# Expert results scattered to their tokens tile by tile, and attention's indirect transfers issued singly

**Profile.** How to read it: one execution, slowest core, us unless ns; L and a number is a source line. 1 busy time by engine, 2 the same in 40 slices (tenths; PEclk the granted TensorE clock), 3 DMA queues, 4 the chain that set the end, 5 groups by cost and what they waited for, 6 DMA issues and landing times.

```text
span 1688.4 us, 32433 instructions
## 1 busy us (share of the span) xinstructions
PE 1553.6 (92%) x10304; PEld 1421.9 (84%) x10304; DVE 1034.9 (61%) x3520; ACT 774.8 (46%) x2213; POOL 555.8 (33%) x828
## 2 busy tenths in 40 slices
PE   5499999999999999999999999999999999889991
PEld 5489988888889888888988888888889898778991
DVE  6766765665655656555655655565555556668884
ACT  1345554554444444444444444444444455445551
POOL 2766102322333332332333233223323322301265
PEclk9999999999999999999999999999999999989996
DMA  6394441000000000000000000000000011125475
GB/s 243 110 306 129 144 141 70 14 1 1 13 14 20 7 26 1 26 13 13 14 14 19 8 20 18 16 4 23 14 14 14 28 46 30 59 85 162 149 241 162
DMA packets 71564, 102.65 MB, mean 61 GB/s; under 512 B 9324, under 2 KB 59116, under 8 KB 71404
## 3 DMA queue, kind: packets, MB, share of 16 engines
q1 hardware_dynamic: 39532, 48.14, 9.1%
q0 software_dynamic: 12288, 33.57, 6.2%
q10 hardware_dynamic: 19584, 18.88, 3.2%
HBM read 58.48 MB, written 42.07 MB: 60 GB/s over the span
## 4 chain that ended last, share of the span: by engine, by line
PE 72%; DVE 13%; POOL 5%; issue 4%; ACT 4%; DMA 1%; DVEq 0%; SPq 0%; POOLq 0%; ACTq 0%
PE bank L446 16%; PE bank L448 15%; PE bank L447 15%; PE bank L607 6%; PE bank L614 5%; PE bank L625 5%; PE bank L606 3%; PE bank L626 2%; POOL hi_plain L1419 2%; POOL area L1432 2%; ACT area L833 2%; PE bank L492 2%; PE bank L522 2%; PE bank L469 1%; PE bank L459 1%
## 5 line engine op out<-in xcount | busy, mean ns | idle before, releaser
L1432 POOL TENSOR_TENSOR area<-area,rsum 128x128 f32<-128x128 f32 (+1 forms) x512 | 248.4, 505 | 812.5 <-DVE rsum L1259 812.4
L723 ACT ACTIVATE area<-bank 128x512 f32<-128x512 f32 (+1 forms) x528 | 282.3, 538 | 405.5 <-PE bank L448 207.8
L833 ACT ACTIVATE area<-area,nmax 128x128 f32<-128x128 f32 (+1 forms) x512 | 228.3, 447 | 304.8 <-DVE nmax L1253 304.5
L446 PE MATMUL bank<-wall_hi,xhi 128*128 128x256 f32 (+2 forms) x1088 | 355.3, 327 | 6.0 <-DVE xlo L1139 5.5
L1265 DVE COPY area<-bank 128x384 f32<-128x384 f32 x256 | 142.5, 557 | 321.8 <-PE bank L614 321.5
L448 PE MATMUL bank<-wall_hi,xlo 128*128 128x256 f32 (+2 forms) x1088 | 319.8, 294 | 0.0
L447 PE MATMUL bank<-wall_lo,xhi 128*128 128x256 f32 (+2 forms) x1088 | 319.3, 293 | 0.0
L1253 DVE CUSTOM_DVE_ANT_0 area<-bank,causal 128x128 f32<-128x128 f32 (+1 forms) x512 | 163.1, 355 | 123.3 <-PE bank L607 120.0
L446 PE MATMUL bank<-xhi,wall_hi 128*128 128x512 f32 x512 | 212.9, 416 | 7.8 <-DVE xlo L1236 7.8
L446 PEld LDWEIGHTS bank<-wall_hi,xhi 128*128 128x128 f32 (+1 forms) x1088 | 206.8, 190 | 15.0 <-issue 13.1
L447 PEld LDWEIGHTS bank<-wall_lo,xhi 128*128 128x128 f32 (+1 forms) x1088 | 208.3, 191 | 0.2
(11 more groups left out here) (164 smaller groups left out, 2835.6 us busy)
## 6 DMA issues: line engine op xcount, KB each, us to landing
y_rows<-area ACTq DMA_DIRECT2D x72, 256.0 KB, 2.9
lo_plain<-ffn_w_dram SPq DMA_DIRECT2D x16, 608.0 KB, 6.8
area<-x_slots SPq DMA_DIRECT2D x72, 128.0 KB
lo_plain<-x_slots SPq DMA_DIRECT2D x72, 128.0 KB
resid<-x_dram SPq DMA_DIRECT2D x8, 512.0 KB, 7.0
lo_plain<-qk_w_dram SPq DMA_DIRECT2D x8, 512.0 KB, 6.3
out_dram<-resid SPq DMA_DIRECT2D x8, 512.0 KB, 3.3
lo_plain<-vo_w_dram SPq DMA_DIRECT2D x7, 512.0 KB, 7.0
```

What stands on the lines that cost most here:

```text
L446: mm(out_, a_hi, b_hi, start=start, stop=False, **kw)
L723: copy = lambda o, i: nc.scalar.activation(o, i, ACT.Copy)
L833: nc.scalar.activation(prob[b][:, cs], prob[b][:, cs], ACT.Exp, bias=nmax[:, b, i:i + 1], scale=-1.0, accum_out=psum_e[:, b, i:i + 1]).the ...
L1432: p.tensor_tensor(prob[b][:, cs], prob[b][:, cs], rsum[:, b, i:i + 1].to_broadcast([P, w]), ALU.mult).then_inc(norm_done, 1)
```

**Old kernel.**

- time, median of 3 runs: 1694.25 us (1692.7 to 1697.7)
- profiled execution: 1690.45 us, span 1688.4 us
- PE busy: 1553.6 us, 92% of the span
- DVE busy: 1034.9 us, 61%
- ACT busy: 774.8 us, 46%
- POOL busy: 555.8 us, 33%
- mean granted clock of PE: 0.985 of full

**Computes.**

```python
def reference(x, W_K, W_Q, W_V, W_O, gate_up, down, router_w):
    x = x + 0.5 * ffn(layernorm(x), gate_up, down, router_w)
    x = x + attn(layernorm(x), W_K, W_Q, W_V, W_O)
    x = x + 0.5 * ffn(layernorm(x), gate_up, down, router_w)
    return x

def ffn(x, gate_up, down, router_w):
    h = x.reshape(-1, 256)                      # 4096 tokens
    probs = softmax(h @ router_w.T)             # 8 experts
    vals, idx = top_k(probs, 2)
    vals = vals / vals.sum(-1, keepdims=True)
    # out[token] = sum over its two experts of
    #   weight * (silu(gate) * up) @ down.T,  gate, up = split(h @ gate_up.T)

def attn(x, W_K, W_Q, W_V, W_O):
    scores = q @ k.T                            # causal mask, / sqrt(128), softmax
    return (attn @ v) @ W_O.T
```

**Patch.** In the second stage each scattered row is 258 wide: behind its 256 values stands its place in `y_tokens`, a plain block of 4096 rows for each of the two choices. Each tile's result is scattered to those places by POOL as soon as ACT has copied it; padding rows go to a place of their own in a trash region. The sums load plain blocks of `y_tokens`, issued by SP, and the search for rows and the gathers of that stage are gone. A result buffer `y_sb` is reused after its scatter has landed. The last group's scatters are issued between the results' scatters from tile 11 on. In attention, POOL issues one gather or scatter after each half head, and at a group's start PE does the first query projection behind the previous heads' work.

```diff
-ADD_AT = 50
-OUT_AT = 58
+ADD_AT = 49
+TOKENS_AT = (47, 48, 56, 60, 64, 68)
+OUT_AT = (57, 61, 65, 69)
...
+ROW = D + 2
+TRASH = 8 * P
+GATHER_HEADS = (3, 4, 6, 7)
...
 # sync
             def load_rows(f, i, row):
...
-                sp.dma_start(xin[f][i % UNROLL], x_slots[bass.ds(row, P), :]).then_inc(s_xin[i % UNROLL], 16)
+                if f == 1 and i >= UNROLL:
+                    sp.wait_ge(target_done, i - UNROLL + 1)
+                sp.dma_start(xin[f][i % UNROLL], (x_slots, x_carry)[f][bass.ds(row, P), :]).then_inc(s_xin[i % UNROLL], 16)
+
+            def load_tokens(g):
+                tokens_stored(sp, enough(g))
+                if g >= 2:
+                    sp.wait_ge(add_step, 2 * TILES * (G + g - 1))
+                for c in range(2):
+                    r0 = TRASH + c * B * S + g * GT
+                    sp.dma_start(got_tokens[g % 2][c], y_tokens[r0:r0 + GT, :].rearrange("(t p) d -> p t d", p=P)).then_inc(s_got_tail[g % 2][c], 16)
...
             ffn_tiles(1)
-            for g in range((MT - 1 - OUT_AT) // 5 + 1, G):
-                store_out(g)
+            for g in range(len(OUT_AT), G):
+                store_out(g - 0)
+                if g + 2 < G and g + 2 >= len(TOKENS_AT):
+                    load_tokens(g + 2)
...
 # tensor
             def head(H, h, new=True, prev=True, prev2=True):
-                if new:
+                if new and h > 0:
                     project(q_done, q_ps, 0, h, q_out, H)
                 if prev:
                     scores(H - 1, 1)
                 if prev2:
                     project_out(H - 2, hpp, 0)
+                if new and h == 0:
+                    project(q_done, q_ps, 0, h, q_out, H)
...
-                    pe.wait_ge(xlo_done, KT * (a + 2))
                     head(H, 0)
...
 # scalar
             def result(f, i, u):
                 act.wait_ge(down_done, n + 1)
-                if not early(n, UNROLL) and u % 2 == 0:
-                    act.wait_ge(s_y[u // 2], 16 * (n // UNROLL))
+                if f == 0 and i >= UNROLL and u % 2 == 0:
+                    act.wait_ge(s_y[u // 2], 16 * (i // UNROLL))
+                if f == 1 and i >= UNROLL:
+                    act.wait_ge(s_tokens[u], 16 * (i // UNROLL))
                 copy(y_sb[u], dn_ps[u % 2][:, 0:D]).then_inc(y_done, 1)
...
 # vector
+            def target_of(i, u):
+
+                v.tensor_scalar(target[:, i % 8:i % 8 + 1], xin[1][u][:, D:D + 1], trash[:, i % 8:i % 8 + 1], None, ALU.max).then_inc(target_done, 1)
...
-                if 20 <= i < 20 + 3 * G and i % 3 == 2:
-                    rows_find(1, (i - 20) // 3)
-                if 20 <= i < 20 + 3 * G and i % 3 == 0:
-                    rows_out(1, (i - 20) // 3)
...
-                    if f == 1 and i >= ADD_AT and (i - ADD_AT) % 5 < 4:
-                        add_tile((i - ADD_AT) // 5, (i - ADD_AT) % 5)
+                    if f == 1 and i >= ADD_AT:
+                        add_tile((i - ADD_AT) // TILES, (i - ADD_AT) % TILES)
...
+            def add_last():
+
+                for c in range(2):
+                    dve.wait_ge(s_got_tail[1][c], 16 * (G // 2))
+                    dve.wait_ge(add_step, 2 * TILES * (2 * G - 1) + TILES * c)
+                    passed()
+                    for t in range(TILES):
+                        add_rows(G - 1, t, c, got_tokens[1][c][:, t, :])
...
 # gpsimd
+            def gather_one(g, t, c):
+
+                if t % 2 == 0 and c == 0:
+                    pool.wait_ge(add_step, 4 * (2 * g + t // 2))
+                    pool.sem_inc(pool_passed, 1)
+                at = g * TILES + t
+                p.indirect_dma_start(got_at[2 * (t % 2) + c], None, y_rows[0:MT * P, :],
+                                     bass.IndirectOffsetOnAxis(ap=row_u[:, c, at:at + 1], axis=0)).then_inc(s_got, 16)
+
+            def scatter_one(r, t, t0, c):
+                g = r - RB
+                if t == 0:
+                    if c == 0:
+                        pool.wait_ge(trash_done, 3)
+                        if g > 0:
+                            pool.wait_ge(*scattered(r))
+                    else:
+                        pool.wait_ge(*half_scattered(r))
+                    pool.sem_inc(pool_passed, 1)
+                    p.tensor_scalar(carried, trash[:, 0:TILES].unsqueeze(2).to_broadcast([P, TILES, 2]),
+                                    float(TRASH + c * B * S + g * GT), None, ALU.add).then_inc(carried_done, 1)
+                    pool.wait_ge(carried_done, 2 * g + c + 1)
+                p.indirect_dma_start(x_carry, bass.IndirectOffsetOnAxis(ap=slot_u[:, c, t0 + t:t0 + t + 1], axis=0),
+                                     xn_carry[t], None).then_inc(s_scatter[scatter_part(r)], 16)
+
+            def tokens_out(i):
+
+                u = i % UNROLL
+                pool.wait_ge(y_done, MT + i + 1)
+                pool.wait_ge(target_done, i + 1)
+                p.indirect_dma_start(y_tokens, bass.IndirectOffsetOnAxis(ap=target[:, i % 8:i % 8 + 1], axis=0),
+                                     y_sb[u], None).then_inc(s_tokens[u], 16)
...
             def attention_group(a, sums, route):
                 for h in range(2, NH):
-                    head(a * NH + h)
-                    if route:
...
-                        if h >= NH - TILES:
-                            scatter(r, (h - (NH - TILES),), (a - 1) * TILES, xn_at)
+                    H = a * NH + h
+                    for c in range(2):
+                        normalise(H - 1 + c, 1 - c)
+                        if sums and h in GATHER_HEADS:
+                            if h == GATHER_HEADS[0] and c == 0:
+                                pool.wait_ge(rows_step, 5 * (a + 2))
+                            gather_one(a + 1, GATHER_HEADS.index(h), c)
+                        if route and h >= NH - TILES:
+                            if h == NH - TILES and c == 0:
+                                routed(RB + a - 1, TILES)
+                            j = 2 * (h - (NH - TILES)) + c
+                            scatter_one(RB + a - 1, j % TILES, (a - 1) * TILES, j // TILES)
...
-            routed(RB + G - 1, TILES)
-            scatter(RB + G - 1, range(TILES), ALLT - TILES, xn_at)
-            for g in range(G):
-                pool.wait_ge(rows_step, 5 * (G + g + 1))
-                stored(pool, 1, enough(g))
...
-                gather(g, range(TILES), got_tail[g % 2], s_got_tail[g % 2])
+            for i in range(MT):
+                if 11 <= i < 11 + 2 * TILES:
+                    if i == 11:
+                        routed(RB + G - 1, TILES)
+                    scatter_one(RB + G - 1, (i - 11) % TILES, ALLT - TILES, (i - 11) // TILES)
+                tokens_out(i)
```

More of the change, by code:

```diff
@@ L76 @@
 WALL_COLS = QK_COLS + FFN_COLS
+ROW = D + 2
+PLANE_COLS = WALL_COLS + 2 * TILES
+TRASH = 8 * P
 FFN_AT = (QK_COLS, 0)
@@ L114, in need_steps @@
 def need_steps(f, ph):
-    return (10, 6)[ph] + len(NEED_LEVELS[f][ph])
+    return (10, 6)[ph] - f + len(NEED_LEVELS[f][ph])
 def list_steps(f, ph):
-    return need_steps(f, ph) + prefix_steps(f, ph) + (16, 13)[ph]
+    return need_steps(f, ph) + prefix_steps(f, ph) + (16, 13)[ph] - 3 * f
 def list_at(f, ph):
@@ L165, in macaron @@
         x_slots = nc.dram_tensor("x_slots", (SPARE + P, D), F32, kind="Internal").ap()
+        x_carry = nc.dram_tensor("x_carry", (SPARE + P, ROW), F32, kind="Internal").ap()
+        y_tokens = nc.dram_tensor("y_tokens", (TRASH + TOPK * B * S, D), F32, kind="Internal").ap()
         y_rows = nc.dram_tensor("y_rows", (MT * P, D), F32, kind="Internal").ap()
         resid = sb("resid", [P, G * GC], F32)
-        with nc.sbuf_tensor("hi_plain", [P, WALL_COLS], F32) as hi_plain:
+        with nc.sbuf_tensor("hi_plain", [P, PLANE_COLS], F32) as hi_plain:
             pass
-        wall_hi = sb("wall_hi", [P, WALL_COLS], F32R)
-        with nc.sbuf_tensor("lo_plain", [P, WALL_COLS], F32) as lo_plain:
+        wall_hi = sb("wall_hi", [P, PLANE_COLS], F32R)
+        with nc.sbuf_tensor("lo_plain", [P, PLANE_COLS], F32) as lo_plain:
             pass
-        wall_lo = sb("wall_lo", [P, WALL_COLS], F32R)
+        wall_lo = sb("wall_lo", [P, PLANE_COLS], F32R)
         wall, plain = (wall_hi, wall_lo), (hi_plain, lo_plain)
@@ L184, in macaron @@
         causal = sb("causal", [P, 2 * P], F32)
+        zero_row = causal[:, 0:ROW // 2].unsqueeze(1).to_broadcast([P, 2, ROW // 2])
         zeros = causal[:, 0:P].unsqueeze(1).to_broadcast([P, D // P, P])
@@ L212, in macaron @@
         tab_end = sb("tab_end", [P, E], I32)
+        trash = sb("trash", [P, 8], F32)
+        target = sb("target", [P, 8], U32)
         nmax = sb("nmax", [P, 2, 2], F32)
@@ L221, in macaron @@
         area = sb("area", [P, 4224], F32)
-        spans_at = [a.rearrange("p (i j) -> p i j", i=3) for a in (spans_first[:], plain[0][:, SPARE_AT:SPARE_AT + 3 * (E * spans(1) + 1)])]
```

(101 more changed lines are left out.)

7 lines of the change are left out of this document (3 added, 4 removed).

**Forecast.** PE, waiting for POOL's probabilities, was taken to bound attention, and POOL's indirect gathers the tail behind the second stage's last tile. 13 + 3 + 19 - 2 = 33 us gained gave 1661 us, range 1650 to 1673.

**Effect.** New time over old: 0.988, so faster.

The changed kernel takes 1673.6 us, median of 4 runs (1672.5 to 1676.9), against 1695.45 us for the kernel before in the same comparison (1692.7 to 1697.7): a ratio of 0.988, 95% interval 0.9861 to 0.9899. That is 22 us faster; 33 were forecast, and 1673.6 lies just above the range. The profiled execution took 1672.47 us with a span of 1670.3 us.

A forecast was written before the change was run, and what follows sets the result against it.

The forecast's parts named there:

- Attention, forecast 16 us: In attention: 13 us back from PE's waits for POOL's probabilities, plus 3 us from moving the first projection.
- POOL's shorter hold-ups: In attention: single transfers hold POOL at most 1.25 us, not up to 5; 13 of PE's 19.6 us waits come back.
- the moved projection: At attention's group starts: moving the first projection brings back 3 of the 5.3 us PE waits for xlo.
- The tail, forecast 19 us: Behind the second expert stage's last tile: the last two groups' 16 gathers go; end at 1669 instead of 1688.4.
- the sum: Tail chain: last needed result 1653.5, scatter landed 1657, two block loads 1661, eight adds (4.2 us) 1665, store 1669.
- The stage's pace, forecast 2 us lost: Second stage: POOL's eight extra scatters from tile 11 and denser adds from tile 49 together cost about 2 us.
- The way to the other side: Second stage: scatters land late, every fourth tile's result waits for its buffer; 58 us over 72 tiles, 1719 us; slower 0.04.

**Why the forecast of 33 us became 22.**

**Outcome and cause.** The kernel got 1.2% faster (1673.6 against 1695.45 us). The gain is attention's: with the attention part alone on the kernel before the time was 1676.8 us, 17 us less, and with the gathers put back in fours in the changed kernel it was 1695.2 us, no faster than before. The rewrite of the second stage netted only about 3 us, hardly more than the spread of the runs: it shortened the tail (from the last tile's row transpose to the end) from 40.9 to 22.1 us and lengthened the stretch of its 72 tiles (first to last row transpose) from 162.7 to 179.2 us.

**Attention, forecast 16 us: right in sum by luck, wrong in its terms.** The first row transpose of the second stage is 15.8 us earlier. The forecast took 13 us from POOL's shorter hold-ups and 3 us from the moved projection. For the first the direction was right. A run of four gathers kept POOL from the probabilities, and PE stood 2.56 us; with one gather between two half heads it stood 1.21 us. PE's timeline of the kernel before and of the changed one at the same place:

```profile
442.69 0.55 PE L614 MATMUL bank<-ident,area 128*128 128x128 f32 x3 [2.56 <-POOL area L1432]
```

```profile
438.95 0.55 PE L660 MATMUL bank<-ident,area 128*128 128x128 f32 x3 [1.21 <-POOL area L1536]
```

But the term was too small: with the projection put back ahead in the changed kernel, the first row transpose came at 1463.2 us, 21.5 us earlier than in the kernel before. A part of this is an edit that the forecast did not name: the second half of each group's adds stands one head later, away from DVE's routing work. With gathers in fours in both kernels, heads 4 to 8 of a group took 39.9 us before and 38.8 us with the adds moved, so this gave about 1.1 us a group; no run had it alone. Putting the gathers back in fours in the changed kernel cost 21.6 us, though PE's listed waits for POOL grew by only 7.9 us. Some of the rest is the clock: behind the long wait the granted clock fell to half in six groups, for about 3.4 us each, once in the kernel before and never in the changed one. By the groups of the kernel before with and without such a spell (40.00 against at most 39.31 us for the first four heads) that is roughly 0.9 us each, an estimate of 5 us in all. What is left beyond that was not told apart.

**The moved projection, forecast 3 us gained: wrong in sign.** The 5.3 us of waits for the tokens' split went, and 9.6 us of waits for the split of the previous heads' output came. In the changed kernel with the projection ahead the wait for the tokens' split is only 1.8 us, so the move had that much to win there. PE needs work to do while DVE makes that split, and the projection had been that work. With the projection ahead again the changed kernel took 1665.5 us, 8.1 us less.

**The tail, forecast 19 us: right in size.** From the last tile's split to the end it took 35.0 us before and 15.9 us after. The 16 indirect gathers at 1.25 us each are gone, and one 4.01 us block load, the adds and the store are left. One link was another: the sum let the last load wait for the last scatter to land, 3.6 us behind the split, while the chain has DVE's adds of an earlier group ahead of it, 4.9 us; the adds behind it took 3.6 us where the sum had 4.2.

**The stage's pace, forecast 2 us lost: this step failed, by 14.5 us.** I priced POOL's extra scatters and DVE's denser adds, and took the block loads only at the end, where nothing else runs. In the middle they share the DMA engines with the row loads of the next tiles, and these had lost their head start: SP now issues a row load only when DVE has read the places out of the buffer's previous rows, 3.3 us ahead of the transposes where it had been about 8 us. The forecast priced neither. The gathers before brought the same 1 MB per group, but paced by POOL at 1.25 us for 128 rows. A window of the kernel before while POOL gathers, with PE busy throughout:

```profile
1604.00:1608.00 4.00, 4.00 (x33) 3.95 (x31) 3.36 (x11) 2.51 (x8) 3.09 (x4) 1.00 0.83 225
```

The plain loads ask for 1 MB at once. The DMA engines are then full for some 4 us (share 1.02), the next row loads land late, and PE waited 12.0 us for rows where it had waited none for them, 9.4 us of it beside the bursts. A row load in a burst took 5.60 us to land: more than the 3.3 us it now has, less than the 8 us it had. PE's waits also brought the clock down: it was busy about half of 5 us, and the granted clock then fell to half for 6.6 us, and later again for 3.2 us, while it was full in this stretch in the kernel before. At most half of these 9.8 us, 4.9 us, is what that cost, by estimate. With the waits that is up to 14.3 of the 15.5 us by which the last 24 tiles were slower (68.6 against 53.1 us). Three runs show that the bursts are needed for it. With the loads in ACT's queue nothing changed (1675.7 us). With a quarter of their bytes it took 1660.4 us. With all the bytes, spread over the tiles, 1663.2 us, 10.4 us less. In the last two the clock stayed full over these tiles. The small costs that the forecast did name came to less than its 2 us at the 48th tile, where the two kernels are within 1 us of each other. By tile 27 the changed kernel had fallen 3.0 us behind, with the scatters and its first waits for rows in that part, and it won 2.0 us back by tile 47, where the search for rows had gone.

**The way to the other side**, results waiting for their buffers because scatters land late, hardly occurred: ACT waited 2.0 us in all for them, in two waits.

**What stays open.** No run kept the bursts and gave the row loads their 8 us back, so how much of the loss an earlier issue alone would remove is not shown. With a quarter of the bytes the last 24 tiles still took 56.8 us against 53.1 before. DVE's adds in every tile where it had been four of five are the likely reason: in the changed kernel's chain DVE stands without a break between the row loads, 2.43 us a tile, where the chain of the kernel before runs over PE, with transposes 2.12 us apart. No run had the adds alone. These are the starts of DVE's split in three tiles in a row:

```profile
1618.24 0.33 DVE xlo L1210
...
1620.68 0.33 DVE xlo L1210
...
1623.11 0.33 DVE xlo L1210
```

The spread loads left 3.1 us of waits for rows. In the timed executions the kernel before lost some 4 us more than in its profile, and these are in no table here.

**What to carry to other kernels.**

When an engine that issued many small transfers is taken off a path, ask what its slow pace was protecting. Bulk loads that replace it should be cut into pieces and spread over the steps of the loop whose own small loads must land in time; another queue does not help where the DMA share is already at 1. Before bulk loads go in, compare how early the small loads are issued with how long they take to land when the engines are full, and look whether the same change adds a wait ahead of their issue. An in-order helper engine should get its transfers one at a time between the pieces of work that the bound engine waits for, and before a piece of PE work is moved behind a wait, see which other wait it had been covering.

**What was not expected of the hardware.**

Two 512 KB loads and one 512 KB store within 2.4 us held the DMA share at 1.02 and 353 GB/s over 4 us, and a 129 KB row load issued in the middle of it took 5.60 us to land by the chain; the issuing queue made no difference to PE's waits (12.0 us from SP's, 12.8 us from ACT's). Indirect gathers of the same bytes, one of 128 rows every 1.25 us, left the share at 0.83 and PE fully busy, though there the row loads also had 7.9 us where they now have 3.3. A single wait of PE can cost more than its length: behind some of the waits of 2.4 to 2.6 us the granted clock fell from 1.00 to 0.50 for 3 to 7 us (behind others, as the one at 442.69 us in the kernel before, it did not), and beside the waits of at most 1.4 us that are left in attention it stayed at 1.00.
